# Attention probabilities transposed on TensorE instead of by DMA, with the steps of the stage staggered

### Which function is being tuned?

```python
xn = _layernorm(x)
# attention: q, k, v of xn, rotary embedding on q and k
s_band = jnp.einsum('bhnqd,bhnkd->bhnqk', Qb, Kband) * scale   # 3 blocks of 64 keys
s_band = jnp.where(mask, s_band, -jnp.inf)
s_sink = jnp.einsum('bhnqd,hsd->bhnqs', Qb, sinks) * scale
p = jax.nn.softmax(jnp.concatenate([s_sink, s_band], axis=-1), axis=-1)
O = einsum(p[..., :S], sinks) + einsum(p[..., S:], Vband)
s = y @ Wo.T + bo                                              # y: O of all heads
# feed-forward
gate, up = jnp.split(einsum('bsh,oh->bso', xn, w_gate_up), 2, axis=-1)
g = silu(einsum('bsi,hi->bsh', silu(gate) * up, w_down))
x = x + s * g
```

### What was edited?

Line numbers are those of the kernel before. TensorE now transposes all six parts of the probabilities into a wider `ps_tp`, VectorE copies them to `pt_sb` and `pts_sb` in four copies, and the DMA transposes with their semaphores are gone. TensorE's order in round j becomes scores of step j, transposes of step j - 1, value matmuls of step j - 2; ScalarE does the exponentials of a step before the evictions of the step two earlier. VectorE's order of steps stays as it was. The DMA queue of the sync engine keeps the 16 stores of the output only.

```diff
--- before.py
+++ after.py
@@ -507,13 +507,13 @@
             cTS, cVS, cSS = base["TS"], base["VS"], base["SS"]
             oc_ = [0, 0]
             tseq = []
-            tseq.append(("sc", 0))
-            tseq.append(("sc", 1))
-            for i in range(NP3):
-                tseq.append(("tp", i))
-                tseq.append(("av", i))
-                if i + 2 < NP3:
-                    tseq.append(("sc", i + 2))
+            for j in range(NP3 + 2):
+                if j < NP3:
+                    tseq.append(("sc", j))
+                if 1 <= j and j - 1 < NP3:
+                    tseq.append(("tp", j - 1))
+                if 2 <= j and j - 2 < NP3:
+                    tseq.append(("av", j - 2))
             for kind, i in tseq:
                 if kind == "sc":
                     cTS += 1; ts_sc[i] = cTS
@@ -523,13 +523,15 @@
                     cTS += 1; ts_av[i] = cTS
             for i in range(NP3):
                 cVS += 1; vs_mx[i] = cVS
-                cSS += 1; ss_ex[i] = cSS
                 cVS += 1; vs_nm[i] = cVS
                 cVS += 1; vs_pt[i] = cVS
-                cSS += 1; ss_oe[i] = cSS
-                c, qt = pairs[i]
-                if qt == NT_OWN - 1:
-                    oc_[c % 2] += 16; ostok[c] = (c % 2, oc_[c % 2])
+            for si in range(NP3 + 2):
+                if si < NP3:
+                    cSS += 1; ss_ex[si] = cSS
+                if si >= 2:
+                    cSS += 1; ss_oe[si - 2] = cSS
+            for c in range(16):
+                oc_[c % 2] += 16; ostok[c] = (c % 2, oc_[c % 2])
 
             def p3_emit_scores(t, i):
                 c, qt = pairs[i]
@@ -553,14 +555,17 @@
                     ctx.wait(t, "VS", vs_pt[i - 2])
                 pt = ps_tp[i % 2]
                 pa, pb = pA_bf[i % 2], pB_bf[i % 2]
-                t.transpose(pt[:, 0:128], pa[:, 0:NS], id_bf[:])
-                ins = t.transpose(pt[:, 128:256], pb[:, 0:NS], id_bf[:])
+                t.transpose(pt[:, 0:128], pa[:, NS:NS + 128], id_bf[:])
+                t.transpose(pt[:, 128:256], pa[:, NS + 128:NS + 256], id_bf[:])
+                t.transpose(pt[0:NS, 256:384], pa[:, 0:NS], id_bf[:])
+                t.transpose(pt[:, 384:512], pb[:, NS:NS + 128], id_bf[:])
+                t.transpose(pt[:, 512:640], pb[:, NS + 128:NS + 256], id_bf[:])
+                ins = t.transpose(pt[0:NS, 640:768], pb[:, 0:NS], id_bf[:])
                 ctx.inc(ins, "TS")
 
             def p3_emit_av(t, i):
                 c, qt = pairs[i]
                 ctx.wait(t, "VS", vs_pt[i])
-                PT.wait(t, pttok[i])
                 if i >= 1:
                     ctx.wait(t, "SS", ss_oe[i - 1])
                 for hh in range(2):
@@ -602,68 +607,50 @@
                     ctx.inc(v.tensor_scalar_mul(pB_bf[i % 2][:], pB_bf[i % 2][:],
                                                 rcB[i % 2][:]), "VS")
                     ctx.wait(v, "TS", ts_tp[i])
-                    v.tensor_copy(pts_sb[i % 2][:, 0:128], ps_tp[i % 2][:, 0:128])
+                    v.tensor_copy(pt_sb[i % 2][:, 0:256], ps_tp[i % 2][:, 0:256])
+                    v.tensor_copy(pt_sb[i % 2][:, 256:512], ps_tp[i % 2][:, 384:640])
+                    v.tensor_copy(pts_sb[i % 2][:, 0:128], ps_tp[i % 2][0:NS, 256:384])
                     ctx.inc(v.tensor_copy(pts_sb[i % 2][:, 128:256],
-                                          ps_tp[i % 2][:, 128:256]), "VS")
+                                          ps_tp[i % 2][0:NS, 640:768]), "VS")
 
             def p3_scalar(sc):
-                for i in range(NP3):
-                    c, qt = pairs[i]
-                    ctx.wait(sc, "VS", vs_mx[i])
-                    if i >= 2:
-                        ctx.wait(sc, "TS", ts_tp[i - 2])
-                        PT.wait(sc, pttok[i - 2])
-                    sc.activation(pA_bf[i % 2][:], psA[i % 2][:], AF.Exp,
-                                  bias=nmA[i % 2][:], scale=1.0,
-                                  accum_out=rsA[i % 2][:])
-                    ctx.inc(sc.activation(pB_bf[i % 2][:], psB[i % 2][:], AF.Exp,
-                                          bias=nmB[i % 2][:], scale=1.0,
-                                          accum_out=rsB[i % 2][:]), "SS")
-                    ctx.wait(sc, "TS", ts_av[i])
-                    if qt == 0 and c >= 2:
-                        OS.wait(sc, ostok[c - 2])
-                    sc.activation(o_buf[c % 2][0:64, qt * 128:(qt + 1) * 128],
-                                  ps_oA[:], AF.Copy)
-                    ctx.inc(sc.activation(o_buf[c % 2][64:128, qt * 128:(qt + 1) * 128],
-                                          ps_oB[:], AF.Copy), "SS")
-
-            PT = Slots(nc, glob, "pt", 2)
-            pttok = [None] * NP3
-            ptc = [0, 0]
-            for i in range(NP3):
-                for _ in range(4):
-                    ptc[i % 2] += 16
-                pttok[i] = (i % 2, ptc[i % 2])
+                for si in range(NP3 + 2):
+                    if si < NP3:
+                        i = si
+                        ctx.wait(sc, "VS", vs_mx[i])
+                        if i >= 2:
+                            ctx.wait(sc, "TS", ts_tp[i - 2])
+                        sc.activation(pA_bf[i % 2][:], psA[i % 2][:], AF.Exp,
+                                      bias=nmA[i % 2][:], scale=1.0,
+                                      accum_out=rsA[i % 2][:])
+                        ctx.inc(sc.activation(pB_bf[i % 2][:], psB[i % 2][:], AF.Exp,
+                                              bias=nmB[i % 2][:], scale=1.0,
+                                              accum_out=rsB[i % 2][:]), "SS")
+                    if si >= 2:
+                        i = si - 2
+                        c, qt = pairs[i]
+                        ctx.wait(sc, "TS", ts_av[i])
+                        if qt == 0 and c >= 2:
+                            OS.wait(sc, ostok[c - 2])
+                        sc.activation(o_buf[c % 2][0:64, qt * 128:(qt + 1) * 128],
+                                      ps_oA[:], AF.Copy)
+                        ctx.inc(sc.activation(o_buf[c % 2][64:128,
+                                                         qt * 128:(qt + 1) * 128],
+                                              ps_oB[:], AF.Copy), "SS")
 
             def p3_sync(s):
-                next_store = 0
-                for i in range(NP3):
-                    c, qt = pairs[i]
-                    ctx.wait(s, "VS", vs_nm[i])
-                    if i >= 2:
-                        ctx.wait(s, "TS", ts_av[i - 2])
-                    pa, pb = pA_bf[i % 2], pB_bf[i % 2]
-                    dst = pt_sb[i % 2]
-                    s.dma_start_transpose(dst[:, 0:128], pa[:, NS:NS + 128]).then_inc(
-                        PT.sems[i % 2], 16)
-                    s.dma_start_transpose(dst[:, 128:256], pa[:, NS + 128:NS + 256]).then_inc(
-                        PT.sems[i % 2], 16)
-                    s.dma_start_transpose(dst[:, 256:384], pb[:, NS:NS + 128]).then_inc(
-                        PT.sems[i % 2], 16)
-                    s.dma_start_transpose(dst[:, 384:512], pb[:, NS + 128:NS + 256]).then_inc(
-                        PT.sems[i % 2], 16)
-                    PT.cnt[i % 2] += 64
-                    if qt == NT_OWN - 1:
-                        ctx.wait(s, "SS", ss_oe[i])
-                        tok = OS.dma(s, d_oscr[c], o_buf[c % 2][:], c % 2)
-                        assert tok == ostok[c]
+                for c in range(16):
+                    last_i = c * NT_OWN + (NT_OWN - 1)
+                    ctx.wait(s, "SS", ss_oe[last_i])
+                    tok = OS.dma(s, d_oscr[c], o_buf[c % 2][:], c % 2)
+                    assert tok == ostok[c]
 
             with ExitStack() as sP3:
                 psA = [sP3.enter_context(nc.psum_tensor(f"psA{i}", [128, 272], F32))
                        for i in range(2)]
                 psB = [sP3.enter_context(nc.psum_tensor(f"psB{i}", [128, 272], F32))
                        for i in range(2)]
-                ps_tp = [sP3.enter_context(nc.psum_tensor(f"ps_tp{i}", [NS, 256], BF16))
+                ps_tp = [sP3.enter_context(nc.psum_tensor(f"ps_tp{i}", [128, 768], BF16))
                          for i in range(2)]
                 ps_oA = sP3.enter_context(nc.psum_tensor("ps_oA", [64, 128], F32))
                 ps_oB = sP3.enter_context(nc.psum_tensor("ps_oB", [64, 128], F32))
```

### Where does the old version spend its time?

The page is one execution under the profiler, slowest core; times in us unless marked ns, Lnnn a source line. Parts: engine busy times, 40 slices in busy tenths (PEclk is TensorE's granted clock), DMA queues, the critical chain, the costliest instruction groups (busy, mean ns, idle before and its releaser), DMA issues.

```text
span 3618.6 us, 32341 instructions; the slowest of 8 cores (3581.2 to 3618.6 us)
## 1 busy us (share of the span) xinstructions
PE 2358.5 (65%) x11143; PEld 1084.3 (30%) x11304; DVE 754.1 (21%) x2033; ACT 537.0 (15%) x1362; POOL 137.3 (4%) x259
## 2 busy tenths in 40 slices
PE   2476769822222222222222499999999999999797
PEld 1232227611111111111111244444444444444343
DVE  4343330011111111111111102121211212120224
ACT  3344332111111111111111100000000000000010
POOL 0000000000000000000000010101000000101000
PEclk9998879955555555555555699999999999999896
DMA  2232122300000000000000261616252534435345
GB/s 94 66 58 42 30 53 38 42 16 16 16 16 16 16 16 16 16 18 17 16 16 16 52 110 35 116 29 112 35 105 47 93 59 82 74 66 103 96 70 174
DMA packets 132669, 190.87 MB, mean 53 GB/s; under 512 B 91792, under 2 KB 92960, under 8 KB 128288
## 3 DMA queue, kind: packets, MB, share of 16 engines
q0 software_dynamic: 41616, 135.04, 21.6%
q1 hardware_dynamic: 90896, 53.75, 5.2%
HBM read 294.36 MB, written 12.58 MB: 85 GB/s over the span
## 4 chain that ended last, share of the span: by engine, by line
PE 48%; DMA 15%; SPq 13%; ACT 10%; DVE 7%; issue 5%; DVEq 1%; POOL 1%; ACTq 0%; POOLq 0%
PE ps_d L793 12%; PE ps_g L767 10%; PE ps_u L779 10%; DMA pt_sb<-pB_bf 8%; SPq L649 4%; SPq L651 4%; DMA wd_ib<-wd_pack 4%; SPq L647 4%; PE ps_v L424 4%; PE ps_s L931 3%; PE ps_qk L355 3%; ACT pA_bf L616 2%; ACT pB_bf L619 2%; DVE t L388 1%; DVE m L391 1%
## 5 line engine op out<-in xcount | busy, mean ns | idle before, releaser
L570 PE MATMUL ps_oA<-pt_sb,v_t 128*64 128x128 bf16 x128 | 36.6, 286 | 745.1 <-DMA pt_sb<-pB_bf 745.1
L767 PE MATMUL ps_g<-xn_f,gbuf 128*128 128x512 bf16 x2006 | 461.6, 380 | 12.8 <-DMA gbuf<-wgu_pack 10.6
L793 PE MATMUL ps_d<-h_ib,wd_ib 128*128 128x512 bf16 x2007 | 451.0, 385 | 26.1 <-DMA wd_ib<-wd_pack 22.7
L779 PE MATMUL ps_u<-xn_f,ubuf 128*128 128x512 bf16 x2008 | 460.1, 379 | 2.1
L355 PE MATMUL ps_qk<-xn_f,wbuf 128*128 128x512 bf16 (+1 forms) x1253 | 277.5, 380 | 126.0 <-DVE k_f L393 74.9
L793 PEld LDWEIGHTS ps_d<-h_ib,wd_ib 128*128 128x128 bf16 x2048 | 202.3, 99 | 274.7 <-issue 40.7
L767 PEld LDWEIGHTS ps_g<-xn_f,gbuf 128*128 128x128 bf16 x2048 | 200.9, 98 | 253.6 <-issue 13.6
L779 PEld LDWEIGHTS ps_u<-xn_f,ubuf 128*128 128x128 bf16 x2048 | 200.4, 98 | 241.6
L818 DVE TENSOR_TENSOR h_ib<-tg,ps_u 128x512 bf16<-128x512 f32 x128 | 88.0, 687 | 816.9 <-PE ps_u L779 816.9
L808 ACT ACTIVATE tg<-ps_g 128x512 f32<-128x512 f32 x128 | 76.4, 597 | 1221.8 <-PE ps_g L767 1221.8
L570 PEld LDWEIGHTS ps_oA<-pt_sb,v_t 128*64 128x64 bf16 x128 | 16.3, 128 | 777.1 <-issue 777.1
(11 more groups left out here) (94 smaller groups left out, 1938.4 us busy)
## 6 DMA issues: line engine op xcount, KB each, us to landing
gbuf<-wgu_pack POOLq DMA_DIRECT2D x64, 512.0 KB, 5.9
ubuf<-wgu_pack POOLq DMA_DIRECT2D x64, 512.0 KB, 6.3
wd_ib<-wd_pack POOLq DMA_DIRECT2D x64, 512.0 KB, 17.6
u_buf<-u_ext SPq DMA_DIRECT2D x17, 1024.0 KB, 6.9
wbuf<-wqkv_pack POOLq DMA_DIRECT2D x32, 512.0 KB, 5.0
vbuf<-v_pack POOLq DMA_DIRECT2D x8, 1024.0 KB, 8.2
wobuf<-wo_pack POOLq DMA_DIRECT2D x16, 512.0 KB, 5.3
out<-out_buf SPq DMA_DIRECT2D x8, 1024.0 KB, 5.3
```

The costliest lines, as they stand in the source:

```text
L767: ins = t.matmul(pg[:], gbuf[ic % 2][:, kc * 128:(kc + 1) * 128], xn_f[:, kc, HALO + tsx * 512:HALO + (tsx + 1) * 512], start=(kc == 0), s ...
L779: ins = t.matmul(pu[:], ubuf[ic % 2][:, kc * 128:(kc + 1) * 128], xn_f[:, kc, HALO + tsx * 512:HALO + (tsx + 1) * 512], start=(kc == 0), s ...
L793: ins = t.matmul(pd[:], wd_ib[:, ic, oc * 128:(oc + 1) * 128], h_ib[:, ic, tsx * 512:(tsx + 1) * 512], start=(ic == 0), stop=(ic == 7))
```

### How long did it take before?

| | |
|---|---|
| time, median of 2 runs | 3695.85 us (3672.85 and 3718.85) |
| the profiled execution's own time | 3620.18 us |
| its span on the slowest core | 3618.6 us |
| TensorE busy | 2358.5 us (65%) |
| VectorE busy | 754.1 us (21%) |
| ScalarE busy | 537.0 us (15%) |
| granted clock in the feed-forward, 2100 to 3240 us | 0.99 |
| VectorE copy of `ps_tp` (16x128) to `pts_sb`, mean | 212 ns |
| slowest and fastest core's span | 3618.6 and 3581.2 us |

### What did the forecast say?

Attention's serial steps, waiting for DMA transposes, bound the kernel; afterwards a chain closed by VectorE would, its terms summing to 5.34 us instead of 10.23. 128 steps save 626 us: from 3696 to 3070 us, range 2985 to 3165.

### What happened to the run time?

Run time went down by 18.1%.

| | before | after |
|---|---|---|
| time, median of all executions | 3692.84 us (3611.99 to 3719.66, 10 runs) | 2964.49 us (2952.38 to 3134.37, 12 runs) |
| ratio to before | 1 | 0.8191, 95% interval 0.8170 to 0.8212 |
| span of the slowest core in the profile | 3618.6 us | 2954.4 us |
| one attention step in that profile | 10.23 us | 4.99 us |

The kernel is faster by 18%. The ratios, and the times given for the experiments, leave out executions in which the cores of one die were granted a lower clock than the others; the medians in the table do not. The two profiles differ by 664.2 us.

A forecast was written before the change was run, and what follows sets the result against it.

The forecast's parts named there:

- 626 us: Attention stage: time forecast to leave the path, 128 x (10.23 - 5.34) us, one step falling from 10.23 to 5.34 us.
- a ring: Attention step after the change: serial chain closed by VectorE, which takes the next maximum only after its copies; 5.34 us.
- two maxima: Attention step, VectorE: two row maxima, twice 0.42 us overlapping, put at 0.77 us.
- handover to the exponentials: Attention step, between the maxima and the exponentials: a handover put at about 0.15 us.
- exponentials until the reciprocal: Attention step: the two exponentials until the reciprocal, 1.15 us, read from 1502.13 to 1503.28 in the profile before.
- reciprocal until the first transpose: Attention step: from the reciprocal to TensorE's first transpose, put at 1.04 us.
- six transposes and handover: Attention step, TensorE: six transposes about 1.33 us, from six value matmuls starting within 0.91 us, then 0.31 and a handover.
- four copies: Attention step, VectorE: four copies of the transposes, estimated at about 0.9 us; a narrow one is 0.21 us.
- TensorE's own work, about 3.9 us a step: Attention step: TensorE's work with the scores, about 3.9 us, fits beside the serial chain, so TensorE does not set the step.
- strongest way to end slower: Feed-forward: its 1140.00 us granted 0.50 instead of 0.99 would double, whole near 4200 us; slower by over 2%: chance 0.01.
- The start of 3696 us: Whole kernel: the time before the change from which the prediction subtracted its saving to reach 3070 us.
- a higher clock in a busier attention stage: Attention stage: if the busier TensorE were granted a higher clock, the transposes would shorten a little more; no size given.

### Why was the prediction right, and where it was off?

**The main cause.** Before, each of the 128 attention steps paid, in the middle of a serial chain, for the flight of the transposed probabilities: TensorE stood idle for 5.77 us of 10.23 us until the DMA had landed. After the change the wait is gone, the step is 4.99 us, and 128 x 5.24 us = 671 us is near the 664.2 us that the profiled span lost (3618.6 to 2954.4 us). The clock has no part in it, with 0.50 in the attention stretch in both profiles, and the other stages hardly any, with 1110.6 us of TensorE time in 1140 us of the feed-forward in both.

**Either half of the change would have done most of it.** With the transposes on TensorE and the old order of the steps, a step took 6.38 us and the kernel 3122.75 us. With a DMA delay of about the same size in place of the DMA transposes (plain copies, which leave out the transposition; 10.15 us a step in the old order) and the staggered order alone, a step took 4.84 us (5.12 us over the stage, in which the output's stores share the queue) and the kernel 2977.69 to 2986.02 us. So the two gains do not add: 3.85 us a step from the one and 5.3 us from the other meet in 5.24 us together. The staggering puts the delay under other work, and transposing on TensorE makes it short. Once the order was staggered, moving the transposes added next to nothing that these runs show, if DMA transposes behave like the copies; DMA transposes in the staggered order were not run. That 4.84 and 4.99 us lie so close does not mean one limit: the one step is as long as the DMA queue's round of four copies (4.85 us), the other as long as a chain through VectorE, and only the second was shortened by another order on VectorE, to 3.64 us; the first was not tried with it. The forecast put its 626 us on both halves together (the DMA transposes leave the step, the value matmuls and evictions move beside the softmax), priced neither alone, and did not see that one of them was nearly enough.

**The circle that remains, term by term.** The forecast added up a ring, a chain that closes on itself: VectorE's maxima release the exponentials, these the scaling, this TensorE's transposes, these VectorE's copies, and only behind its copies does VectorE take the next step's maxima. The profile after has the same ring (in brackets the times of one step):

| term of the ring | forecast, us | measured, us |
|---|---|---|
| two maxima (1104.90 to 1105.67) | 0.77 | 0.77 |
| handover to the exponentials (to 1105.82) | 0.15 | 0.15 |
| exponentials until the reciprocal (to 1106.97) | 1.15 | 1.15 |
| reciprocal until the first transpose (to 1108.01) | 1.04 | 1.04 |
| six transposes and handover (1103.02 to 1104.23) | 1.33 | 1.21 |
| four copies (1104.23 to 1104.90) | 0.9 | 0.67 |
| step | 5.34 | 4.99 |

The first four terms came out as forecast; three of them were read from the profile before, and the handover of 0.15 us, for which the forecast gave no source, was a guess that hit. What was off is the sizing of the new work: copies 0.23 us too long and transposes 0.12 us too long, 0.35 us x 128 = 45 us in all. Copies in a row start 0.20 to 0.21 us apart at 256 columns and 0.13 us apart at 128, less than the 0.28 to 0.29 and the 0.20 us that each lasts, and it is the starts that add up in the ring.

**That VectorE, and not TensorE, sets the step** was right. The forecast had said so because TensorE's own work, about 3.9 us a step, fits beside the ring. With the maxima of the next step taken ahead of the copies, and not one instruction less, the step fell from 4.99 to 3.64 us and the kernel to 0.7671 of before. There TensorE is busy for 420.00 of 420.00 us: now it does bound the step, at 3.64 us, near the 3.9 us that the forecast gave it.

**The clock.** The forecast's strongest way to end slower was a feed-forward granted 0.50 instead of 0.99 behind a denser attention stage. It did not happen: the attention stage kept 0.50 and the feed-forward 0.99.

**Level.** 626 us were forecast and 664 us came off the span. The start of 3696 us is the median of 3672.85 and 3718.85 us, while the profiled execution of before, from which the terms were read, took 3620.18 us. So of the about 105 us by which 3070 us lies above the median of 2964.49 us, 76 us (3696 - 3620) come from the start and 38 us (664 - 626) from the stage: the 45 us of the mis-sized terms, less 7 us by which the span lost less than 128 x 5.24 us. The profiled execution of after lies 9 us below its median, which makes up the rest. Against a start of 3620 us the same forecast would have been 2994 us.

**Transposes and early issue.** The Trainium skill, "VectorE: DVE Perf Modes", section "The three transpose paths", puts a 128x128 bf16 transpose at 390 ns on TensorE and 1309 ns by DMA. The trace is near it on the DMA: the four issues of a step of the kernel before lie 1.14 to 1.28 us apart (1504.19, 1505.33, 1506.60, 1507.88), though each lands a median of 2.3 us after its issue. On TensorE the trace shows less than the page's figure: one takes 0.26 to 0.31 us here, and six, two of them of 16 columns, hold TensorE for 1.04 us until its next matmul starts (1103.02 to 1104.06). The Trainium skill, "DMA: Bandwidth & Descriptors", section "Rules for kernel authors", says to issue a DMA early and wait for its semaphore late, so that its setup overlaps with compute. The run with the chained copies and the staggered order agrees: with the same chain of copies, 4.84 us a step and not 10.15.

### What carries over to other kernels?

When one engine waits for a short transfer in every step of a serial loop, first ask which order of the steps would put that flight under other work; making the transfer faster and hiding it are two ways to the same gain, and here they did not add (3.85 and 5.3 us a step apart, 5.24 us together). Then write down the ring that stays, with the engine that closes it: an instruction of step i that waits (here VectorE's copies) holds back the one of step i + 1 behind it in the same engine's list (here the maxima), and exchanging the two took the step from 4.99 to 3.64 us. For the sum, take start-to-start distances from the trace for instructions in a row (0.20 to 0.21 us for the wide copies), and not their durations (0.28 to 0.29 us).

### What did the runs show of the hardware?

With VectorE's maxima taken ahead of its copies, TensorE was busy for all of the 420.00 us from 760 to 1180 us, and its granted clock was 0.50 throughout, the 1.2 GHz level. Before the stage, in the v projection (640 to 680 us), it had been 1.00, the 2.4 GHz level; then TensorE stood idle for 16.43 us until the masks of the attention stage had landed. The clock was 0.50 from 720 us to 1205 us, and 0.88 in the next 25 us, in which the feed-forward is under way. From that run (stretches as above, then TensorE's first matmul of the stage):

```profile
640.00:680.00 40.00, 40.00 (x332) 30.44 (x329) 0.00 (x0) 7.30 (x19) 1.06 (x2) 1.00 0.41 65
...
760.00:1180.00 420.00, 420.00 (x2080) 175.06 (x2080) 259.38 (x1156) 183.67 (x694) 0.00 (x0) 0.50 0.03 11
1180.00:1205.00 25.00, 14.50 (x73) 6.21 (x72) 8.18 (x38) 6.35 (x24) 2.16 (x4) 0.50 0.15 29
1205.00:1230.00 25.00, 23.19 (x98) 10.14 (x99) 1.38 (x2) 3.07 (x4) 1.06 (x2) 0.88 0.67 108
```

```profile
725.52 0.38 PE L547 MATMUL psA<-masks_bf,id_bf 128*128 128x272 bf16 x1 [16.43 <-DMA masks_bf<-masks]
```

The forecast had left room for a higher clock in a busier attention stage; none of the five kernels that were profiled beside the kernel before had it there. A plain DMA copy of 128x128 bf16 from SBUF to SBUF took a median of 1.7 us from issue to landing, a DMA transpose of the same tile 2.3 us; in a row on one queue the copies held it 0.46 to 0.52 us each (medians), the transposes 1.09 to 1.23 us.
